# Mamba and attention stages: row weighting and normalisation moved between engines, prologues rearranged

**Profiler page.** One profiled execution on the slowest core, in us unless ns is written; L12 is line 12 of the kernel. 1 busy time (PEld: TensorE's weight loads), 2 busy tenths in 40 slices (PEclk: granted clock), 3 DMA queues, 4 the chain that ended last, 5 costly groups with the idle time before them and its releaser, 6 DMA issues. The chain is left out here.

```text
span 3073.1 us, 38531 instructions
## 1 busy us (share of the span) xinstructions
PE 2557.0 (83%) x11128; PEld 1679.4 (55%) x11128; DVE 2343.7 (76%) x4111; ACT 1753.3 (57%) x3004; POOL 1427.7 (46%) x1514
## 2 busy tenths in 40 slices
PE   6899287878889889776898699769989889887999
PEld 5777143333334334225776588546655555554887
DVE  6698379999999999997698545577778677774444
ACT  3487355556556656523476455347767667665555
POOL 2475678887888888862474630211111111210000
PEclk7899588999899999996899799869999999998999
DMA  2156222222222222221256200000000000001000
GB/s 68 35 156 124 76 64 68 68 70 69 69 67 76 75 70 73 72 59 40 43 155 121 73 21 1 12 1 1 1 1 1 2 1 2 1 1 38 8 8 14
DMA packets 99373, 146.10 MB, mean 48 GB/s; under 512 B 12892, under 2 KB 50524, under 8 KB 98980
## 3 DMA queue, kind: packets, MB, share of 16 engines
q1 hardware_dynamic: 82052, 98.41, 10.7%
q0 software_dynamic: 16608, 44.78, 6.6%
q10 hardware_dynamic: 512, 0.53, 0.1%
HBM read 124.78 MB, written 18.87 MB: 47 GB/s over the span
## 5 line engine op out<-in xcount | busy, mean ns | idle before, releaser
L1664 POOL TENSOR_TENSOR a_hc<-a_H,a_cb 128x512 f32<-128x512 f32 x512 | 623.5, 1229 | 170.3 <-DVE a_H L1552 163.7
L1364 PE MATMUL a_Y<-a_hc,ident 128*128 128x512 f32 x1024 | 532.3, 632 | 48.8 <-POOL a_hc L1664 45.1
L2104 DVE TENSOR_REDUCE a_mx<-a_W 128x1 f32<-128x512 f32 (+3 forms) x768 | 397.0, 549 | 163.8 <-PE a_W L1908 111.1
L2010 ACT ACTIVATE a_pt<-a_W 128x512 f32<-128x512 f32 (+3 forms) x768 | 353.8, 492 | 231.4 <-PE a_W L1921 228.1
L1471 ACT ACTIVATE a_dA<-a_dt,a_aneg 128x512 f32<-128x512 f32 x512 | 341.5, 715 | 239.8 <-DVE a_H L1552 130.2
L1364 PEld LDWEIGHTS a_Y<-a_hc,ident 128*128 128x128 f32 x1024 | 186.2, 196 | 291.8 <-POOL a_hc L1664 184.0
L1921 PE MATMUL a_W<-a_Q,a_K 128*128 128x512 f32 (+3 forms) x768 | 304.2, 401 | 5.3 <-issue 3.1
L2252 POOL TENSOR_TENSOR a_spare<-a_zero 128x1 f32<-128x1 f32 x128 | 27.2, 212 | 587.6 <-ACT a_pt L2010 587.6
L1905 PE MATMUL a_W<-a_K,a_Q 128*128 128x512 f32 (+3 forms) x768 | 275.1, 365 | 11.0 <-DVE a_mx L2104 10.6
L1301 PE MATMUL a_Bp<-a_bcs,a_sel 128*128 128x512 f32 x256 | 175.2, 686 | 113.4 <-DVE a_H L1552 113.0
L411 ACT ACTIVATE m_raw<-m_U,m_wg 128x512 f32<-128x512 f32 x248 | 174.5, 705 | 118.0 <-PE m_U L306 110.0
(11 more groups left out here) (314 smaller groups left out, 6390.6 us busy)
## 6 DMA issues: line engine op xcount, KB each, us to landing
a_cb<-a_crow SPq DMA_DIRECT2D x256, 256.0 KB, 3.2
m_orows<-m_yt SPq DMA_DIRECT2D x46, 256.0 KB, 2.5
t_wst<-ternary_w SPq DMA_DIRECT2D x22, 256.0 KB, 3.0
m_xrows<-m_pool SPq DMA_DIRECT2D x16, 256.0 KB, 2.3
m_xg<-m_xrows,m_gidx POOLq DMA_INDIRECT x184, 3.2
out<-x SPq DMA_DIRECT2D x8, 256.0 KB, 2.3
m_wg<-moe_ws SPq DMA_DIRECT2D x2, 516.0 KB, 4.4
a_hc<-mamba_conv_rows SPq DMA_DIRECT2D x1, 1024.0 KB, 5.1
```

The lines of the kernel that those rows point to most:

```text
L1364: pe.matmul(Y[:, h, :], ident[:], hc[:, g % HCRING, :], start=False, stop=v == NS - 1).then_inc(s_y, 1)
L1664: pool.tensor_tensor(hc[:, G % HCRING, :], H[:, s, span], cb[:, v % RING, :], ALU.mult).then_inc(s_hc, 1)
L2010: act.activation(pt[:, u % PR, 0:BLK - r * P], W[:, 3 + u % 3, 0:BLK - r * P], ACT.Exp).then_inc(s_exp, 1)
L2104: dve.tensor_reduce(dst, W[:, s % 3, 0:min(BLK, (t + 1) * P - c * BLK)], AX, ALU.max)\
```

**Old kernel.**

| | us |
|---|---|
| median of 3 runs (lowest to highest) | 3075.01 (3070.93 to 3080.83) |
| the profiled execution's own time | 3075.01 |
| its span in the profile | 3073.1 |
| DVE busy in the span | 2343.7 (76%) |
| POOL busy in the span | 1427.7 (46%) |
| within 615 to 855 us (Mamba blocks): DVE busy of 240 | 232.12 |
| same stretch: ACT busy | 135.10 |
| same stretch: POOL busy | 199.06 |
| same stretch: PE busy | 191.76 |

**Reference program.**

```python
x = x + 0.5 * moe(layernorm(x))        # 8 experts, top 2, and a shared one
x = x + mamba(layernorm(x))            # two directions, 256 channels, 16 states
x = x + 0.5 * moe(layernorm(x))
x = x + 0.5 * ternary_ffn(layernorm(x))
x = x + attention(layernorm(x))        # 16 heads of size 8, causal
x = x + 0.5 * ternary_ffn(layernorm(x))
```

```python
x, z = split(h @ in_proj_w.T)
x = silu(causal_conv4(x) + conv_b)
x_dbl = x @ x_proj_w.T
dt = softplus(x_dbl[:8] @ dt_proj_w.T + dt_proj_b)
h_t = exp(dt * A) * h_{t-1} + (dt * x) * B_t      # 16 states, step by step in t
y = (sum over states of C_t * h_t + D * x) * silu(z)
out = y @ out_proj_w.T
```

**Change tried.** In Mamba, ACT multiplies the fetched rows by their weights in place (`weigh`) and DVE adds them in two operations of 512 columns (`add`), where `combine` had eight of 128 columns. The normalisation goes from DVE to ACT, as scale and bias; POOL works out the bias -mean*rstd. The prologue prepares the weights before the first rows, takes SiLU straight from PSUM for the first block, issues the fetches before H is set to zero, and does the softplus's elementwise operations and u of the first block on DVE, not POOL. In attention, two casts go from DVE to ACT, three of the four groups of Q are set to zero by DMA, the first normalisation comes before the weights' splitting, POOL's other memsets wait for it, and the four Q and K projections of the prologue write four banks of W.

```diff
+    def weigh(self, act, ring, b, c, s_weighed):
+        if c == 0:
+            act.wait_ge(self.landed[b % 4], 32 * TPB * (self.run * NBLK // 4 + b // 4 + 1))
+        for t in range(TPB):
+            n = b * TPB + t
+            at = (c * TPB + t) * P
+            last = act.activation(ring[:, b % 4, at:at + P], ring[:, b % 4, at:at + P], ACT.Copy,
+                                  scale=self.wab[:, c, n:n + 1])
+        last.then_inc(s_weighed, 1)
+
+    def add(self, dve, ring, s_weighed, s_read, x, b, ch):
+        xb = x[:, b * BLK:(b + 1) * BLK]
+        for c in range(2):
+            dve.wait_ge(s_weighed, 2 * b + c + 1)
+            last = dve.tensor_tensor(xb, xb, ring[:, b % 4, c * BLK:(c + 1) * BLK], ALU.add)
...
# mamba, ScalarE
+                def normalize(tb):
+                    i, _, c = place(tb)
+                    act.wait_ge(s_rstd, i + 2 if i else c + 1)
+                    for t in range(TPB):
+                        tile = i * TPS + c * TPB + t
+                        last = act.activation(xn[:, t, :], x[:, tile * P:(tile + 1) * P], ACT.Identity,
+                                              bias=mv[:, tile, 1:2], scale=rstd[:, tile:tile + 1])
+                    last.then_inc(s_xn, 1)
...
+                back.weigh(act, ring, 0, 0, s_weighed)
+                back.weigh(act, ring, 0, 1, s_weighed)
+                normalize(0)
...
+                    elif kind == "x" and tb == 0:
+                        act.activation(xs[:, 0, part, :], O[:], ACT.Silu, bias=vecs[:, 0, 0, part:part + 1])\
+                           .then_inc(s_Oa, 1)
...
                     for v in range(NS):
+                        for c in range(2):
+                            if (b, v + 2 - c) in RETURNS:
+                                back.weigh(act, ring, RETURNS[b, v + 2 - c][0], c, s_weighed)
+                        if b > 0 and slot_of(b, -2, "T")(v):
+                            normalize(uses[v + 2][2])
+                        if (b, v) == (-1, 7):
+                            back.weigh(act, ring, 1, 0, s_weighed)
+                            back.weigh(act, ring, 1, 1, s_weighed)
+                        if (b, v) == (-1, 12):
+                            normalize(1)
...
# mamba, VectorE
-                returned(0)
-                statistics(GROUPS[0])
                 dve.wait_ge(s_ldw, 32)
                 for k in range(2 * TAPS):
                     last = dve.tensor_tensor(taps[:, k, :], taps[:, k, :], wi[:, 0:256], ALU.mult)
                 last.then_inc(s_wc, 1)
-                normalize(0)
                 dve.wait_ge(s_wh, 2)
                 dve.tensor_tensor(wzl[:], wi[:, 256:512], wzh[:].bitcast(F32), ALU.subtract).then_inc(s_wl, 1)
                 dve.tensor_tensor(wcv[1], taps, wcv[0].bitcast(F32), ALU.subtract).then_inc(s_wl, 1)
+                returned(0)
+                statistics(GROUPS[0])
...
+                        if b < 0:
+                            if slot_of(b, 3, "dt")(v):
+                                _, part, _ = uses[v - 3]
+                                dve.wait_ge(s_ln, part + 1)
+                                dve.tensor_tensor(rl[:, part, :], rl[:, part, :], ln[:], ALU.add).then_inc(s_sr, 1)
...
# mamba, GpSimd
                 fetch(2 * TPB)
+                pool.memset(H[:], 0.0).then_inc(s_cst, 1)
                 root(0)
...
# attention
+        ZEROS = tuple((Q[:, n:n + GH, :].rearrange("p h c -> p (h c)"), w["zeros"].bitcast(F32R))
+                      for n in range(GH, GROUPS * GH, GH))
+        def early(v):
+            return -5 <= v <= -2
+        def out_bank(v):
+            return W[:, v + 5, :] if early(v) else M[:]
...
+                act.activation(idr[:], ident[:], ACT.Copy)
+                act.activation(mneg[:], mask[:], ACT.Copy).then_inc(s_pre, 1)
...
                 statistics(range(TPS), Chain(dve, s_gch))
+                dve.wait_ge(s_rstd, 1)
+                normalize(0)
                 dve.wait_ge(s_ld, 16 * len(LOADS))
-                dve.tensor_tensor(bsc[:], bias[:], scale[:], ALU.mult)
-                dve.tensor_copy(idr[:], ident[:])
-                dve.tensor_copy(mneg[:], mask[:]).then_inc(s_pre, 1)
+                dve.tensor_tensor(bsc[:], bias[:], scale[:], ALU.mult).then_inc(s_bsc, 1)
...
                 rstd_of(0, slice(0, TPS))
+                for dst, src in ZEROS:
+                    pool.dma_start(dst, src).then_inc(s_zero, 16)
+                pool.wait_ge(s_xn, 1)
                 pool.memset(Q[:, 0:GH, :].bitcast(F32), 0.0).then_inc(s_cst, 1)
                 pool.memset(V[:], 0.0).then_inc(s_cst, 1)
                 pool.memset(mt[:], 0.0).then_inc(s_cst, 1)
-                pool.memset(Q[:, GH:, :].bitcast(F32), 0.0).then_inc(s_cst, 1)
```

More of the change, by code:

```diff
@@ L103, in fetch @@
             .then_inc(self.landed[b % 4], 16)
+    def weigh(self, act, ring, b, c, s_weighed):
[12 more added lines that the diff above has]
+            last = dve.tensor_tensor(xb, xb, ring[:, b % 4, c * BLK:(c + 1) * BLK], ALU.add)
+            if c == 0:
+                ch.step(last)
+                ch.join()
+        last.then_inc(s_read, 1)
+        dve.wait_ge(s_read, b + 1)
     def combine(self, dve, ring, s_read, x, b, ch):
@@ L1162, in silus_of @@
         if b == -1:
-            return {4: (0, None)}
+            return {}
         if b == 0:
@@ L1230, in mamba @@
         s_gch = sem("gch")
-        s_read = sem("read")
+        s_read, s_weighed = sem("read"), sem("weighed")
         s_pad, s_xn, s_xh = sem("pad"), sem("xn"), sem("xh")
@@ L1327, in o_use @@
                     elif kind == "xp":
-                        pe.wait_ge(s_xs, tb + 1)
+                        if tb == 0:
+                            pe.wait_ge(s_Oa, through("A", b, v - 1))
+                        else:
+                            pe.wait_ge(s_xs, tb)
                         for h in range(HALF):
@@ L1390, in _ @@
             def _(act):
-                nc.scalar.preload_act_table_set("natural_log_exp_and_others")
-                act.wait_ge(s_cst, 5)
+                nc.scalar.preload_act_table_set("silu_and_others")
+                act.wait_ge(s_cst, 4)
                 act.activation(xh[:, 0:PADW], pads[:], ACT.Copy).then_inc(s_pad, 1)
@@ L1398, in _ @@
                 act.activation(wzh[:], wi[:, 256:512], ACT.Copy).then_inc(s_wh, 1)
+                def normalize(tb):
[6 more added lines that the diff above has]
+                    last.then_inc(s_xn, 1)
                 act.wait_ge(s_wc, 1)
                 act.activation(wcv[0], taps, ACT.Copy).then_inc(s_wh, 1)
+                back.weigh(act, ring, 0, 0, s_weighed)
+                back.weigh(act, ring, 0, 1, s_weighed)
+                normalize(0)
                 act.wait_ge(s_ld, 16 * len(LOADS))
-                act.activation(aneg[:], alog[:], ACT.Exp).then_inc(s_aexp, 1)
                 def o_read(b, v, use):
@@ L1411, in o_read @@
                         act.activation(xh[:, padded(c)], O[:], ACT.Copy).then_inc(s_xh, 1)
+                    elif kind == "x" and tb == 0:
+                        act.activation(xs[:, 0, part, :], O[:], ACT.Silu, bias=vecs[:, 0, 0, part:part + 1])\
+                           .then_inc(s_Oa, 1)
+                        if part == 1:
+                            act.wait_ge(s_Oa, through("A", b, v))
+                            nc.scalar.preload_act_table_set("natural_log_exp_and_others")
+                            act.activation(aneg[:], alog[:], ACT.Exp).then_inc(s_aexp, 1)
                     elif kind == "x":
@@ L1504, in returned @@
                 def returned(b):
-                    back.combine(dve, ring, s_read, x, b, ch)
+                    back.add(dve, ring, s_weighed, s_read, x, b, ch)
                 def statistics(group):
@@ L1515, in statistics @@
                     last.then_inc(s_mv, 1)
[L1517 to L1524, removed]
                 def gate(b):
@@ L1588, in _ @@
                             gate(b - 1)
-                        if b > 0 and slot_of(b, -2, "T")(v):
-                            normalize(uses[v + 2][2])
                         if slot_of(b, 2, "T")(v):
@@ L1601, in _ @@
                             dve.tensor_tensor(xb, xb, O[:], ALU.add).then_inc(s_Od, 1)
+                        if b < 0:
[3 more added lines that the diff above has]
+                                dve.tensor_tensor(rl[:, part, :], rl[:, part, :], ln[:], ALU.add).then_inc(s_sr, 1)
+                            if slot_of(b, 4, "dt")(v):
+                                _, part, _ = uses[v - 4]
+                                dve.wait_ge(s_um, part + 1)
+                                dve.tensor_tensor(um[:, part, :], um[:, part, :], ee[:], ALU.subtract).then_inc(s_co, 1)
+                            if slot_of(b, 5, "dt")(v):
+                                _, part, _ = uses[v - 5]
+                                dve.wait_ge(s_sr, part + 1)
+                                dve.wait_ge(s_co, part + 1)
```

(64 more changed lines are left out.)

**Forecast.** The prediction took DVE to set the pace in the Mamba blocks and serial chains to bound the Mamba prologue; 27 (blocks) + 11 (Mamba prologue) + 18 (attention prologue) = 56 us, so 3075 becomes 3019 us, range 2996 to 3044.

**After the run.** Change in run time: -1.5%.

The changed kernel takes 3029.26 us (median of 7 runs, 3025.70 to 3030.73); the kernel before took 3074.22 us (median of 8, 3067.28 to 3080.83). The ratio is 0.9852, with a 95% interval of 0.9838 to 0.9867, so the change is worth 45 us, and 41 to 50 by the interval.

A forecast was written before the change was run, and what follows sets the result against it.

The forecast's parts named there:

- Attention prologue: Attention prologue: casts on ACT and normalisation ahead start the first projection 18 us earlier, V gains 1 or 2; counted 18 us.
- Mamba prologue: Serial chain from first landed rows at 326.6 to first product at 376.4 us: counted 11 us gained.
- Earlier fetches and weights: Mamba prologue: earlier fetches and weights prepared while DVE idles should give some 4 us.
- SiLU from PSUM: Mamba prologue: taking SiLU from PSUM should give 2 us.
- The softplus on DVE: Mamba prologue: eight operations of about 1.27 us on POOL become 0.67 us on DVE, giving about 7 us.
- the weighing in front of it: Mamba prologue: weighing the second block's rows on ACT in the middle of the chain costs 1 or 2 us.
- Mamba blocks: Mamba blocks, where DVE sets the pace: 31 to 36 us leave DVE, some turns into waits; counted 27 us.
- the price of an addition: Mamba blocks: twelve 128x512 additions on DVE at 0.67 us cost 8 us, up to 13 for sharing SBUF with POOL.
- the share that is given back: Mamba blocks: of 31 to 36 us off DVE, some turns into waits for PE and POOL, leaving 27.
- The route to a slower kernel: Every Mamba block: twelve ACT stalls of 6 us delay decays, zeros' DMAs late; costs 75 us, giving 3094; chance of slower 0.03.

**Why the prediction was right in sign and 11 us too large.**

The prediction was 3019 us in a range of 2996 to 3044, a gain of 56 us; the kernel took 3029.26 us, a gain of 45. The largest single cause is the attention prologue, 21.1 us: with the attention part of the change alone the prologue took 28.6 us instead of 49.7 and the kernel got faster by 17.5 us (ratio 0.9937, 0.9913 to 0.996). The Mamba stage gave as much in two places, 9.6 us in its prologue and 11.5 us in its blocks.

**Attention prologue: 18 us predicted, 21.1 measured.** The reading was that the first transposes waited behind DVE's casts, which stood 16.8 us behind POOL's memsets. The first transpose now comes 19.4 us sooner after the first statistics, and the other 1.7 us lie behind it, where V no longer waits for its bank. But neither "casts on ACT" nor the DMA of zeros, which the change also makes, pays by itself. With only the casts moved the kernel took 3071.1 us against 3069.7: the normalisation, the next DVE instruction that a memset keeps out, took 15.91 us instead of 2.14. With the zeros set by a late memset, not by DMA, the prologue still took 28.6 us. What is left is the order: the normalisation comes first and POOL's memsets wait until it is done, which the prediction's sum doesn't name. That its term came out near is in part luck. Whether the order would do with the casts left on DVE, behind the normalisation, was not run. The Trainium skill, "SBUF — State Buffer", section "Who interferes with whom", says that copies, casts and tensor_scalar of DVE can take a pair of SBUF ports which GpSimd needs too, and that the later one is blocked until the other finishes. The trace agrees that such instructions are blocked (16.8 and 15.9 us), and goes further: they stayed blocked through the next memsets as well, though those started later.

**Mamba prologue: 11 us predicted, 9.6 measured.** Earlier fetches and weights were to give 4 us and gave 1.1: the first rows were taken up only 0.6 us sooner (326.01 instead of 326.63), and weighing on ACT, two more operations on POOL for the scale and bias, and a normalisation of 1.65 us on ACT where DVE took 1.10 ate most of what the prepared weights saved. SiLU from PSUM was to give 2 and gave 2.4. The softplus on DVE was to give 7 and gave 5.6 (14.1 us from its first operation on ACT to the first product, where it took 19.7), and the weighing in front of it cost 1.0 of the 1 to 2 set aside. The other 1.5 us the prediction didn't see: the projection in front of the softplus took 1.91 us and not 3.42, at a granted clock of 1.00 and not 0.55, after 0.98 us of idle TensorE and not 3.42. These parts are read from two timelines; no run took them apart.

**Mamba blocks: 27 us predicted, 11.5 measured. This is the step that failed**, and in two terms.

First, the price of an addition. It was taken as 0.67 us from products of the same size, with an allowance to 13 us for all twelve; they took 19.8 us, 1.65 each on average. The products have one operand in PSUM; the additions have both in SBUF, and so stand behind POOL's multiplications. With an operation of one SBUF operand in their place, twelve took 8.1 us and the blocks were 12.5 us shorter. So moving the weighing to ACT took 5.4 us off DVE, not 12 to 17; with the weighing back on DVE alone the blocks were 5.2 us longer, which is within what two executions can differ by. The same page of the Trainium skill has this rule in the same section, that a DVE instruction with two SBUF inputs contends with a GpSimd instruction that reads SBUF; the 1650 and 672 ns agree.

Second, the share that is given back. DVE shed 24 us in the blocks (25.2 + 18.7 - 19.8) and 12 came back as waits (6, against the one of three traces of the old blocks that took 1007.0 us and not 1000). The prediction set 4 to 9 us aside for this, as a general effect of PE and POOL being over 80% full. It isn't general: the one-operand experiment took 11.7 us off DVE and gained 12.5. It hangs on the place. Three of the six normalisations, 4.58, 3.62 and 2.50 us (10.7 together), stood at the start of the third block of a sequence, where PE is behind with the next row of B. At those places DVE's waits were 1.66, 2.01 and none, and became 5.72, 4.81 and 3.19, 10.1 us more. In the first sequence the stretch from the block's first product to the next one that waits for PE lasted 20.0 us before and 20.1 after. With the six normalisations back on DVE alone, DVE was busy 18.6 us more and the kernel was 10.5 us slower.

The route to a slower kernel, with ACT stalling at its new work and holding up the decays, did not happen: DVE waited 2.5 us for decays in the blocks, where it had waited 2.0.

The profiled executions differ by 52 us, the medians by 45. Of the 52, 8.5 us lie in a part of attention that wasn't changed. In the eight traces it took 714 to 729 us, in no order of the changes.

**What to carry to other kernels.**

Price an instruction not by its size alone but by where its operands lie and what GpSimd does beside it: fp32 additions of 128x512 took 0.69 us while GpSimd wasn't computing and 1.65 us on average beside its multiplications. Before work is moved off the engine that sets the pace, look at each place where that work stands: what stands just before a wait for another engine is free already, and only the rest is gained. When several instructions of one kind queue behind the same obstacle, moving the first one moves the wait to the next; move the obstacle, as the delayed memsets did.

**What the runs showed of the hardware.**

A DVE instruction that GpSimd keeps out does not get in between two GpSimd instructions that follow closely. With the casts moved alone, the first operation of the normalisation began at 1987.75 us, during one memset, took 14.31 us and outlasted two more memsets, which began at 1990.74 and 1991.63; the casts of the kernel before did the same for 16.8 us. In the Mamba blocks two additions took 4.24 us together while GpSimd went through three instructions without a gap; two maxima with one operand in SBUF took 1.38 us at the same place. Each of these waits so ended when GpSimd paused, not when the instruction was done that stood in the way at first. A split with both operands in SBUF (128x1024) took 1.22 us beside a memset, so a memset keeps out casts and normalisations but not this.
